# A graph layer in one program: the clearing split over two engines, loads moved to another queue, shorter routing rounds, more filler matmuls

## The edit

In the first stage, GpSimd's single clearing of four planes of `zT` becomes two planes and a part of the third; VectorE clears the rest in three pieces, two early and one after the weights are scaled. Fourteen loads of parameters go from ScalarE's queue to the sync queue, ahead of the stores of y. VectorE normalizes group 0 before the statistics of group 1; ScalarE's second square root stands behind its third tile, and its last one three tiles before the end. TensorE does `hidden(0)` and `weights(0)` before the sum of the strays. In the routing stage the four pieces of choosing an expert take three tile steps instead of four, the ranks come one step earlier, and both pieces of finding the slots stand in one step, two steps before the old second one. Ahead of the experts stand 18 filler matmuls instead of 13.

```diff
--- before.py
+++ after.py
@@ -68,8 +68,8 @@
 LAST_C = CAP - 3 * P
 TRASH = E * SLOTS
 CHOICE_STEP = TB + 3
-RANK_STEP = 2 * TB + 3
-SLOT_STEP = 2 * TB + 4
+RANK_STEP = 2 * TB + 2
+SLOT_STEP = 2 * TB + 3
 ROW = D + E + 1
 SKIP = 1 << 16
 PAIRS = EG // 2
@@ -323,6 +323,12 @@
             sp.wait_ge(S["zeros_ready"], 1)
             load_scalars(0)
             sp.dma_start(ea_sb[:], ea).then_inc(S["edges_in"], 16)
+            sp.wait_ge(S["fc1_zero"], 1)
+            for to, of in ((fc1_sb[0:8, :], fc1[0:8, 0:MUL]), (fc2_sb[:], fc2), (wys[:, :, 1, :], w_s), (wqkv[:], w_qkv), (gpre[:], g_pre),
+                           (wz[:], w_z), (memkt[:], mem_kt), (memk[:], mem_k), (memv[:, 0:HD], mem_v), (wout[:], w_out),
+                           (bout_b[:], b_out.partition_broadcast(P)), (gout_b[:], g_out.partition_broadcast(P)),
+                           (gatew[:], gate_w), (gateb_b[:], gate_b.partition_broadcast(P))):
+                sp.dma_start(to, of).then_inc(S["later_in"], 16)
 
             for t in range(NT):
                 sp.wait_ge(S["y_sb"], t + 1)
@@ -390,9 +396,10 @@
         @block.gpsimd
         def _(pool):
 
-            nc.gpsimd.memset(zT[:, 0:4], 0.0).then_inc(S["zeroed"], 1)
-
-            pool.wait_ge(S["zeroed"], 1)
+            nc.gpsimd.memset(zT[:, 0:2], 0.0).then_inc(S["zeroed"], 1)
+            nc.gpsimd.memset(zT[:, 2, 0:1500], 0.0).then_inc(S["zeroed"], 1)
+
+            pool.wait_ge(S["zeroed"], 5)
             pool.wait_ge(S["src_in"], 16)
             pool.wait_ge(S["y_stored"], 16 * NT)
 
@@ -463,12 +470,6 @@
             A = nc.scalar
             for to, of in ((wys[:, :, 0, :], w_y), (node_a_sb[:], node_a)):
                 act.dma_start(to, of).then_inc(S["weights_in"], 16)
-            act.wait_ge(S["fc1_zero"], 1)
-            for to, of in ((fc1_sb[0:8, :], fc1[0:8, 0:MUL]), (fc2_sb[:], fc2), (wys[:, :, 1, :], w_s), (wqkv[:], w_qkv), (gpre[:], g_pre),
-                           (wz[:], w_z), (memkt[:], mem_kt), (memk[:], mem_k), (memv[:, 0:HD], mem_v), (wout[:], w_out),
-                           (bout_b[:], b_out.partition_broadcast(P)), (gout_b[:], g_out.partition_broadcast(P)),
-                           (gatew[:], gate_w), (gateb_b[:], gate_b.partition_broadcast(P))):
-                act.dma_start(to, of).then_inc(S["later_in"], 16)
 
 
             def root(g):
@@ -487,17 +488,19 @@
                 A.activation(ysb[:, t, :], ps[:, 2 + t % 2, 0:256], ACT.Identity, scale=node_a_sb[:, t:t + 1]).then_inc(S["y_sb"], 1)
 
             root(0)
-            root(1)
             act.wait_ge(S["weights_in"], 32)
             x_transposed(0)
             for t in range(NT):
                 if t + 1 < NT:
                     x_transposed(t + 1)
                 y_scaled(t)
+                if t == 2:
+                    root(1)
                 if t % TB == TB - 1 and t // TB + 2 < NODE_TURNS:
                     root(t // TB + 2)
-            act.wait_ge(S["size_ready"], 1)
-            A.activation(n_norm, n_size, ACT.Sqrt, scale=float(D)).then_inc(S["norm_ready"], 1)
+                if t == NT - 3:
+                    act.wait_ge(S["size_ready"], 1)
+                    A.activation(n_norm, n_size, ACT.Sqrt, scale=float(D)).then_inc(S["norm_ready"], 1)
 
 
             def evacuate(p):
@@ -674,6 +677,8 @@
             V.memset(es_sb[:], 0.0)
             V.memset(kmax_run, -FLT_MAX)
             V.memset(zeros[:], 0.0).then_inc(S["zeros_ready"], 1)
+            V.memset(zT[:, 2, 1500:NZ], 0.0).then_inc(S["zeroed"], 1)
+            V.memset(zT[:, 3, 0:1000], 0.0).then_inc(S["zeroed"], 1)
 
 
             def statistics(g):
@@ -700,7 +705,9 @@
             statistics(0)
             dve.wait_ge(S["weights_in"], 16 * 2)
             V.tensor_scalar(wys[:, :, 0, :], wys[:, :, 0, :], Y_SCALE, None, ALU.mult).then_inc(S["wy_ready"], 1)
-            for g in range(NODE_TURNS):
+            normalized(0)
+            statistics(1)
+            for g in range(1, NODE_TURNS):
                 if g + 1 < NODE_TURNS:
                     statistics(g + 1)
                 normalized(g)
@@ -719,6 +726,7 @@
             V.tensor_scalar(gout_b[:], gout_b[:], math.sqrt(D), None, ALU.mult)
             V.tensor_scalar(bout_b[:], bout_b[:], 1.0 / HEADS, None, ALU.mult)
 
+            V.memset(zT[:, 3, 1000:NZ], 0.0).then_inc(S["zeroed"], 1)
             dve.wait_ge(S["edges_in"], 48)
             V.tensor_copy(first_f, first_i[0:1, 3:3 + EG]).then_inc(S["first_row"], 1)
             link(V.tensor_copy(relf, dst_i[:]))
@@ -751,7 +759,7 @@
             dve.wait_ge(S["y_stored"], 16 * NT)
             V.memset(kv[:, :, 2 * HD:KV], 1.0)
             flag = dve.value_load(flag_i[0:1, 0:1], min_val=0, max_val=ET * P)
-            dve.wait_ge(S["zeroed"], 1)
+            dve.wait_ge(S["zeroed"], 5)
 
 
             def products(g):
@@ -1049,12 +1057,14 @@
                         x2_variance(t // TB - 1)
                 if t % TB == 2 and TB < t < NT + TB:
                     x2_scales(t // TB - 1)
+                r, step = divmod(t - SLOT_STEP, TB)
+                if step == 0 and 0 <= r < NODE_TURNS:
+                    slots_found(r, 0)
+                    slots_found(r, 1)
                 r, step = divmod(t - CHOICE_STEP, TB)
-                if 0 <= r < NODE_TURNS:
-                    expert_chosen(r, step)
-                r, step = divmod(t - SLOT_STEP, TB)
-                if 0 <= r < NODE_TURNS:
-                    slots_found(r, step)
+                if step < 3 and 0 <= r < NODE_TURNS:
+                    for piece in ((0,), (1, 2), (3,))[step]:
+                        expert_chosen(r, piece)
 
 
             dve.sem_inc(S["xbT_sb"], 1)
@@ -1148,15 +1158,6 @@
                 if t + 1 < NT:
                     transposes(t + 1)
                 lin1(t)
-
-            pe.wait_ge(S["consts_in"], 16)
-            pe.wait_ge(S["first_row"], 1)
-            T.matmul(ps[:, 7, 0:EG], ones[0:1, :], first_f, start=True, stop=True).then_inc(S["first_ps"], 1)
-            pe.wait_ge(S["later_in"], 16 * 14)
-            for k in range(2):
-                last = T.matmul(ps[:, 5, 0:E], ones, gatew[:, k, :], start=(k == 0), stop=(k == 1))
-            last.then_inc(S["gsum_ps"], 1)
-
 
             def hidden(i):
 
@@ -1287,13 +1288,21 @@
                 if OM_SLOT <= p < OM_SLOT + NT:
                     attention(p - OM_SLOT)
 
+            pe.wait_ge(S["later_in"], 16 * 14)
+            hidden(0)
+            pe.wait_ge(S["consts_in"], 16)
+            pe.wait_ge(S["first_row"], 1)
+            T.matmul(ps[:, 7, 0:EG], ones[0:1, :], first_f, start=True, stop=True).then_inc(S["first_ps"], 1)
+            for k in range(2):
+                last = T.matmul(ps[:, 5, 0:E], ones, gatew[:, k, :], start=(k == 0), stop=(k == 1))
+            last.then_inc(S["gsum_ps"], 1)
+            pe.wait_ge(S["scaled"], 1)
+            pe.wait_ge(S["y_sb"], NT)
+            weights(0)
             pe.wait_ge(S["strays_sum"], 1)
             T.matmul(ps[0:1, 6, 0:1], flag_f[:, 0:1], ones[:, 0:1], start=True, stop=True).then_inc(S["flag_ps"], 1)
-            hidden(0)
-            pe.wait_ge(S["scaled"], 1)
+            q_input_transposes(0)
             pe.wait_ge(S["flag_ready"], 1)
-            weights(0)
-            q_input_transposes(0)
             flag = pe.value_load(flag_i[0:1, 0:1], min_val=0, max_val=ET * P)
             for p in range(PAIRS):
                 i, h = divmod(p, 2)
@@ -1398,7 +1407,7 @@
                     keep_busy(4, 1)
                 if t % TB == RANK_STEP % TB and t >= RANK_STEP:
                     ranks(t // TB - RANK_STEP // TB)
-            keep_busy(13, 5)
+            keep_busy(18, 5)
             pe.sem_inc(S["yexp_ps"], 1)
 
             def rows_transposed(pair, s):
```

## The program it belongs to

```python
xn = layernorm(x)
# 1. message passing: y = lin1(xn) per node, gathered per edge, weighted, summed per target node
y = lin1(xn) * node_attr
mids = products(w(edge_scalars), y[src], edge_attr)
agg = segment_sum(mids, dst, 3125)
x = x + (sc(xn) + lin2(agg)) * node_attr + linear_attention(xn)
# 2. eight experts: each token goes to its best one, in order of arrival, 489 places each
h = layernorm(x)
idx = argmax(h @ gate_w + gate_b)
pos = running count of tokens with the same idx
buf[idx, pos] = h                       # places beyond capacity are dropped
x = x + (relu(buf @ w1 + b1) @ w2 + b2)[idx, pos] * probability
```

## Where the time went without the edit

| | |
|---|---|
| time, median of 3 | 882.73 us |
| profiled execution | 883.69 us, span 881.6 us |
| busy: PE, VectorE, ScalarE, GpSimd | 92%, 69%, 30%, 57% |
| granted clock, 0 to 20 us | 0.86 |
| granted clock, 40 to 45 and 45 to 50 us | 0.68 and 0.64 |
| granted clock, 640 to 660 us | 0.77 |
| granted clock, 660 to 740 us | 1.00 |
| starts of lin2 (line 1350) in the routing stage | 1.33 us apart |

### Profiler output for the unedited kernel

How to read it: one execution, slowest core, us unless ns; L and a number is a source line. 1 busy time by engine, 2 the same in 40 slices (tenths; PEclk the granted TensorE clock), 3 DMA queues, 4 the chain that set the end, 5 groups by cost and what they waited for, 6 DMA issues and landing times. The chain is left out here.

```text
span 881.6 us, 25388 instructions
## 1 busy us (share of the span) xinstructions
PE 812.3 (92%) x9773; PEld 577.7 (66%) x9773; DVE 610.8 (69%) x1736; ACT 262.7 (30%) x641; POOL 504.3 (57%) x510
## 2 busy tenths in 40 slices
PE   6899999999999887999999999899889999999994
PEld 5667676776677666776665566589447766677663
DVE  8777888888787888887788788768105533455334
ACT  2733232323233135412333432035131223211220
POOL 5177777777777777777777777604613322233211
PEclk8989999999999999999999999999979999999997
DMA  9435555333343333333333333354523344343200
GB/s 306 142 112 156 157 165 147 110 110 107 108 115 107 107 112 103 111 107 107 109 110 107 108 112 107 97 170 143 201 82 126 106 141 149 103 134 109 81 7 9
DMA packets 51155, 105.76 MB, mean 120 GB/s; under 512 B 12721, under 2 KB 32716, under 8 KB 48994
## 3 DMA queue, kind: packets, MB, share of 16 engines
q0 software_dynamic: 24240, 63.46, 25.0%
q1 hardware_dynamic: 24642, 39.42, 13.5%
q10 hardware_dynamic: 2160, 1.35, 0.5%
HBM read 88.59 MB, written 18.10 MB: 121 GB/s over the span
## 5 line engine op out<-in xcount | busy, mean ns | idle before, releaser
L404 POOL DMA_INDIRECT w_sb<-y_dram,idx_sb x416 | 403.4, 970 | 155.4 <-issue 123.7
L768 DVE TENSOR_TENSOR region<-ps,w_sb 128x384 f32<-128x384 f32 x416 | 210.5, 547 | 0.0
L1204 PE MATMUL ps<-work,region 128*64 128x24 f32 x2496 | 202.3, 217 | 0.0
L1206 PE MATMUL ps<-work,region 128*64 128x24 f32 x2496 | 199.6, 212 | 0.0
L1206 PEld LDWEIGHTS ps<-work,region 128*64 128x64 f32 x2496 | 181.4, 139 | 0.0
L1204 PEld LDWEIGHTS ps<-work,region 128*64 128x64 f32 x2496 | 180.3, 139 | 0.0
L1201 PE MATMUL ps<-work,region 128*64 128x24 f32 x832 | 117.7, 220 | 35.4 <-DVE region L768 34.4
L764 DVE TENSOR_TENSOR region<-ps,w_sb 128x256 f32<-128x256 f32 x208 | 87.4, 420 | 78.1 <-DMA w_sb<-y_dram,idx_sb 73.4
L1202 PE MATMUL ps<-work,region 128*64 128x72 f32 x832 | 136.2, 246 | 0.0
L1201 PEld LDWEIGHTS ps<-work,region 128*64 128x64 f32 x832 | 81.3, 137 | 80.7 <-DVE region L768 63.6
L1178 PE MATMUL ps<-fc_sb,h_sb 64*128 64x256 f32 x832 | 122.0, 413 | 0.6 <-ACT h_sb L517 0.6
(11 more groups left out here) (187 smaller groups left out, 1066.9 us busy)
## 6 DMA issues: line engine op xcount, KB each, us to landing
w_sb<-in_w SPq DMA_DIRECT2D x8, 1024.0 KB
zT<-in_w SPq DMA_DIRECT2D x8, 1024.0 KB
w_sb<-y_dram,idx_sb POOLq DMA_INDIRECT x416
resid<-in_x SPq DMA_DIRECT2D x5, 640.0 KB, 9.4
y_dram<-region SPq DMA_DIRECT2D x25, 128.0 KB, 1.7
out<-resid SPq DMA_DIRECT2D x5, 640.0 KB, 3.6
buf_dram<-zeros SPq DMA_DIRECT2D x8, 397.5 KB, 3.8
zT<-buf_dram SPq DMA_DIRECT2D x8, 397.5 KB, 5.1
```

Source lines behind the costliest of these rows:

```text
L404: pool.indirect_dma_start(xg[:, k, j, :], None, y_dram[:], bass.IndirectOffsetOnAxis(ap=idx_sb[:, g, j:j + 1], axis=0)).then_inc(rows_in[k ...
L768: last = V.tensor_tensor(prod[:, b, j, 128:512].rearrange("p (c a u) -> p c a u", c=3, a=2), bc(w[:, j, 128:256].rearrange("p (a u) -> p a ...
L1204: T.matmul(bank[0:64, c - 1], prod[:, b, j, c * P:c * P + 64], m[:, 0], start=False, stop=(j == GT - 1 and c == 3), skip_group_check=True)
L1206: last = T.matmul(bank[64:128, 3], prod[:, b, j, c * P + 64:(c + 1) * P], m[:, c], start=False, stop=(j == GT - 1 and c == 3), skip_group_ ...
```

## Timing with the edit

The kernel now needs 0.89% less time.

The changed kernel takes 874.25 us (873.21 to 877.35, 4 runs) against 882.68 us (880.05 to 882.8): 8.4 us less by the medians. The ratio is 0.9911, 95% interval 0.9894 to 0.9929, which is 7.9 us (6.3 to 9.4) of the time before; further on, "by the ratio" means such a conversion. The time lies in the predicted range of 869 to 877 and 1.75 us above the predicted 872.5.

What follows compares the result with a forecast made beforehand. Three touched stretches have different bounds; the gather loop between, bound by GpSimd's issue, passes an earlier start on in full. First stage 5 us plus routing and first expert 5.2 us gave 10.2: 872.5 us, range 869 to 877.

Steps and rivals of the forecast that it cites:

- 2.2 us from earlier slots: Routing stage: slots come two tile steps of 1.33 us earlier, but scatters also wait for normalized rows; gain 2.2 us.
- 0.8 lost to fillers that outlast the rows: Ahead of the experts: five more fillers extend TensorE's work by 4.3 us, ending slightly after the rows; 0.8 us lost.
- 3.8 from the full clock: First expert: with the 6.31 us gap closed, transposes take 1.00 instead of 1.89 us, layer 1 13.1 instead of 15.96.
- VectorE waited for GpSimd's clearing: First stage: a 128x5 VectorE addition, 7.45 to 11.67 us, was locked out until GpSimd's clearing ended at 11.65.
- the warm-up matmuls would hide the rest of the wait: First stage: tile 0 is ready near 8.5 us, but warm-up matmuls hold it until 12.2; 2.5 us gained.
- five tiles would run on the full clock: First stage: five tiles at 1.28 us each on the low clock should mostly run at 0.77; up to 2.5 us more.
- the loop ends a fixed time after the first gather: Edge loop: GpSimd issues 416 gathers back to back, so whatever brings the first gather forward counts in full.
- the order: First stage: with the clearing split and group 0 normalized ahead of the second statistics, tile 0 is ready near 8.5 us.
- the strongest way to slower: First stage: stores stuck behind fourteen loads, first gather 2 us later, fillers regaining only part; about 885 us, slower given 0.03.

## Looking back

### Why the prediction was right, and where its sum was too large

**The main cause.** The change gains at two places. In the first stage, splitting the clearing frees VectorE 4 us earlier, and the last gather ends 2.5 us earlier in the traces; the kernel with the new first stage alone took 880.17 us against 883.19, a ratio of 0.9973 (0.9946 to 1.0000), or 2.4 us. At the first expert, fillers that close TensorE's pause and earlier rows shorten the stretch from the last gather to the end, from 311.2 us before to 305.9 in the trace with this part alone; that kernel took 879.40 us against 882.46, a ratio of 0.9961 (0.9940 to 0.9983), or 3.4 us. The whole change has 0.9911 (0.9894 to 0.9929), or 7.9 us. That the two parts simply add up is not shown by the times: their ratios come to 5.8 us, each uncertain by about 2, while the traces would have 2.5 and up to 5.3.

**Right: the first expert.** Predicted were 2.2 us from earlier slots, 0.8 lost to fillers that outlast the rows, and 3.8 from the full clock: 5.2 in all. From the last gather to the end it took 311.2 and 310.1 us in the two traces with the old rounds and 13 fillers, and 305.8 and 305.9 in two with the new ones: 4.2 to 5.4 us less. In the changed kernel's own trace, where the clock was low ahead of the experts, it took 307.7, and the 3.4 us by the times are less than predicted too, so the mechanism is shown and its size is not settled. The clock's part is shown by taking the five fillers back: TensorE then paused 3.99 us, its granted clock was 0.50, transposes took 1.89 instead of 1.01 us and layer 1 took 16.44 instead of 13.38, and the stretch to the end grew to 309.4 us, by 3.6. The Trainium skill, "TensorE: Matmul & The Clock Gate", section "What's actually happening", says that activity holds the throttle off and idleness brings it back; at the first expert the traces agree, with full clock after a pause of 1.79 us and half after 3.99. In the first stage a granted 0.50 followed pauses of 2.29 and 2.54 us, but a pause of 2.59 us left it at 1.00, so which pause the clock bears is open. Putting the old rounds back cost 1.7 to 1.8 us in the stretch to the end. The loss of 0.8 us was too large: without the low clock described below, fillers end 0.1 to 0.2 us after the rows could have landed. That compares when the transposes started after the last gather: 68.9 us in both traces with fillers up to the end and no low clock there, and 68.8 us with 13 fillers, where the rows ended the wait.

**Right: VectorE waited for GpSimd's clearing.** With the clearing in one piece in an otherwise changed kernel, an addition over 128x5 values was issued at 7.51 us and ended at 11.68, just behind the clearing's end at 11.65. In the two traces of the old first stage it was issued at 7.45 and 7.69 and ended at 11.67 both times; with the clearing split it took 0.17 us. The kernel with one clearing took 878.74 us against 883.19, a ratio of 0.9952 (0.9934 to 0.9970), while a kernel with the split but the old order of statistics and normalization had 0.9888 (0.9853 to 0.9923): the intervals do not meet. In the Trainium skill, "SBUF — State Buffer", section "Who interferes with whom" describes one port pair that the two engines share as an exclusive lock, which `tensor_scalar` can need. The trace agrees, with 4.17 us for this instruction; the statistics ran beside the same clearing at their usual 1.73 us for five.

**Too large: what the wait is worth.** The prediction counted 2.5 us because the warm-up matmuls would hide the rest of the wait, and up to 2.5 more because five tiles would run on the full clock: 5 us. Here the sum was too large: 2.4 us by the times, 2.5 at the last gather. With the clearing split VectorE sets the pace: it takes up the next group 4.15 us after the last (15.40 to 19.55), while TensorE's five tiles take 3.85 at the full clock (0.77 each), and TensorE waits for it. With the one clearing in the otherwise changed kernel, tile 0 came 1.3 us later than with the split, but group 1 was normalized 3.2 us later and the first gather came 3.2 us later (39.33 against 36.09), at the full clock throughout. So the wait costs what it costs VectorE's chain, and not what the warm-up matmuls leave of it. The low clock is a price beside it that differs from run to run: in the old first stage TensorE worked almost without a gap from 14.72 us on (busy 21.2 of the 22 us from 14 to 36), and group 1, normalized from 18.41 us, came to its transposes only at 20.79 in the trace before: there TensorE set the pace.

**Also too large: one trace as the base.** The first gather moved by 4.5 us between the two traces, but a second trace of the same old first stage has it at 39.29, not 40.58. TensorE's transposes began at 14.72 us in both; but in the trace before, the clock was still at 0.50 between 18 and 20 us, in the other at 0.96. Against the second, the gain at the first gather in five kernels with the split is 2.3 to 3.5 us.

**Not quite: "the loop ends a fixed time after the first gather".** The gathers were back to back in every trace, but 416 of them took 529.8 to 532.0 us, and the trace before was the shortest. The last gather ends at 570.4 to 570.6 us in the three traces that have the one clearing, and at 567.5 to 569.0, on average 568.0, in the five with the split: 2.5 us remain of the first stage's gain.

**Of no effect: the order.** The split with the old order of VectorE's and ScalarE's work had its first gather at 35.80 us, and the new order and queues without the split at 39.33, as the old first stage had it (39.29). These last two kernels differ in nothing but that order, the queues and the order of TensorE's work ahead of the loop, and their ratios are 0.9952 (0.9934 to 0.9970) and 0.9961 (0.9940 to 0.9983). The loads moved to the sync queue did not hold the stores up, which was the strongest way to slower in the prediction: the first gather followed the end of the last y tile by 2.6 us both before (37.96 to 40.58) and after (33.48 to 36.09).

### What to carry to other kernels

Before splitting or moving work between engines, look for an instruction that lasts many times its usual length and ends with another engine's: its price is what it delays on the engine that sets the stage's pace, not what the next consumer happens to hide. Fillers should last just up to the data they wait for: here the last pause was closed to within 0.2 us, and five fillers were worth 3.6 us in the traces, and about 2 by the times. In the one trace with a last pause of 1.8 us the clock stayed at full, while in the first stage a pause of 2.3 us was followed by half the clock. Give a part's gain with its interval: here each is known only to about 2 us. And a single trace is a weak base for a difference of 1 to 2 us in a kernel whose stages differ by that much from run to run.

### What the runs showed of the hardware that was not expected

- The low clock can return in the middle of the work. In the trace after, the granted clock was 0.50 from 614 to 617 us, after the short waits at the end of the routing rounds; ahead of it TensorE was busy for 0.92 and 0.89 of two single microseconds. From the last gather to the last fillers it took 55.3 us there and 53.4 in the two traces with the whole tail and no low clock, and since TensorE is last at this place with 18 fillers, those 1.9 us went into the time. Its rows:

```profile
600.00:613.00 13.00, 12.92 (x185) 1.00 0.42 140
613.00:614.00 1.00, 0.89 (x6) 0.85 0.77 278
614.00:617.00 3.00, 3.00 (x4) 0.50 0.95 238
617.00:620.00 3.00, 3.00 (x17) 0.98 0.99 383
```

  The columns of this view by windows are the window, its length, TensorE's busy time and instructions, granted clock, DMA share and GB/s. The kernel with the new first stage alone had such a spell too (granted 0.54 from 614 to 617 us, after a microsecond with 0.85 busy). With 13 fillers the changed kernel has the same instructions up to there and no spell, after a microsecond with 0.89 busy, and the one with the old rounds has none either, after 0.85. So the short waits alone do not decide it; what does was not found.
- Clearing costs nearly the same on both engines: 6,480 values per partition took 5.50 us on GpSimd (0.85 ns each), and 1,740 took 1.51 us on VectorE (0.87 ns each). VectorE's memsets ran beside GpSimd's without a wait.
- One gather of 128 rows mostly takes 0.95 us with 0.30 between two, but some in each trace take 1.0 to 1.5 us, and at other places in each run. That they are the cause of the loop's 529.8 to 532.0 us is what the busy times of 403.4 and 405.4 us suggest; why they are longer was not tried.
